# Waiting per token tile instead of once for all three, in VectorE's layer norm and top-1 search

## What was changed

In both places a single wait for all three results of the first group of instructions is replaced by three waits, one ahead of each instruction of the second group, each for its own tile's result. The instructions of VectorE that compute, their order and their signals stay as they are. `wait_apart` also waits for `gp_const` where the count is not a constant.

```diff
@@ layernorm
                 for t in range(RT):
                     dve.bn_stats(st[:, t, :], src[t]).then_inc(s[stat], 1)
-                wait_apart(dve, s[stat], n * RT + RT, s["gp_const"])
                 for t in range(RT):
+                    wait_apart(dve, s[stat], n * RT + t + 1, s["gp_const"])
                     dve.bn_aggr(mv[:, t, :], st[:, t, :]).then_inc(s[mean], 1)
@@ choose
                 for t in range(RT):
                     dve.max(top[:, t, :], logits[:, t, :]).then_inc(s["top_ok"], 1)
-                wait_apart(dve, s["top_ok"], e * RT + RT, s["gp_const"])
                 for t in range(RT):
+                    wait_apart(dve, s["top_ok"], e * RT + t + 1, s["gp_const"])
                     dve.max_index(top_i[:, t, :], top[:, t, :], logits[:, t, :]).then_inc(s["topi_ok"], 1)
```

## The program it belongs to

```python
# x: (64, 375, 128) f32; tok pools to 187 tokens per batch row
h = tok_mixer(x)                      # 4 recurrent tanh layers, mean, pooling by 2
h = h + attn(layernorm(h))            # 8 heads: softmax(x Q x^T) x V
xf = layernorm(h).reshape(-1, D)
logits = xf @ gate_w.T                # 8 experts
wts, idx = top_k(logits, 1)           # wts = softmax(wts) = 1
y = chosen expert's silu(xf w1) * (xf w3) @ w2
y = y + gelu(xf @ sw1.T) @ sw2.T
return h + y

def layernorm(x, eps=1e-5):
    m, v = mean(x, -1), var(x, -1)
    return (x - m) / sqrt(v + eps)
```

## Baseline

| | before |
|---|---|
| median, us (lowest to highest) | 1598.61 (1597.42 to 1599.26) |
| profiled execution, us | 1599.26 |
| its span, us | 1597.4 |
| mean granted TensorE clock | 0.995 |
| TensorE (PE) busy | 1556.4 us, 97% |
| VectorE (DVE) busy | 1048.7 us, 66% |
| ScalarE (ACT) busy | 934.5 us, 59% |
| GpSimd (POOL) busy | 915.6 us, 57% |
| statistics (L723), both norms | 43.2 us, 192 instructions |
| aggregates (L726), both norms | 20.1 us, 192 instructions |
| maxima (L772) | 9.5 us, 96 instructions |
| index search (L775), its two instructions together | 21.4 us, 192 instructions |

### Profiler output for the unedited kernel

How to read it: one execution, slowest core, us unless ns; L and a number is a source line. 1 busy time by engine, 2 the same in 40 slices (tenths; PEclk the granted TensorE clock), 3 DMA queues, 4 the chain that set the end, 5 groups by cost and what they waited for, 6 DMA issues and landing times. The chain is left out here.

```text
span 1597.4 us, 40261 instructions
## 1 busy us (share of the span) xinstructions
PE 1556.4 (97%) x11485; PEld 1293.0 (81%) x11486; DVE 1048.7 (66%) x2954; ACT 934.5 (59%) x2131; POOL 915.6 (57%) x1199
## 2 busy tenths in 40 slices
PE   6999999999999999999999999999999999999996
PEld 2688787787788787787887787887778789999996
DVE  2467777777777777777777777778410136777774
ACT  4566666666666666666666666665433335555553
POOL 6556666665666665666665666652477643444443
PEclk9999999999999999999999999999999999999998
DMA  3001001001001001001001001001454312222221
GB/s 126 11 20 36 26 26 35 24 29 34 24 24 34 24 29 34 24 24 34 24 29 34 24 24 34 25 21 56 135 169 151 119 60 69 70 70 74 70 67 41
DMA packets 82643, 79.47 MB, mean 50 GB/s; under 512 B 11816, under 2 KB 70828, under 8 KB 82448
## 3 DMA queue, kind: packets, MB, share of 16 engines
q1 hardware_dynamic: 72112, 58.70, 12.4%
q0 software_dynamic: 9888, 19.67, 3.6%
q10 hardware_dynamic: 576, 0.27, 0.1%
HBM read 46.22 MB, written 33.18 MB: 50 GB/s over the span
## 5 line engine op out<-in xcount | busy, mean ns | idle before, releaser
L477 POOL TENSOR_TENSOR sq<-xl 128x374 f32<-128x374 f32 x256 | 206.1, 809 | 227.8 <-ACT xl L590 227.1
L1062 PE MATMUL score_ps<-xnT,wide 128*128 128x187 f32 x1512 | 304.5, 324 | 0.0
L842 DVE TENSOR_REDUCE neg_max<-score_ps 128x2 f32<-128x374 f32 x378 | 205.2, 543 | 140.4 <-PE score_ps L1062 132.2
L1062 PEld LDWEIGHTS score_ps<-xnT,wide 128*128 128x128 f32 x1512 | 245.9, 190 | 38.6 <-issue 0.6
L1001 PE MATMUL side_ps<-sq,w_out_c 128*128 128x374 f32 x496 | 206.0, 497 | 6.7 <-POOL sq L477 6.5
L758 DVE COPY wide<-side_ps 128x384 f32<-128x384 f32 x256 | 142.0, 555 | 107.1 <-PE side_ps L1033 100.5
L590 ACT ACTIVATE xl<-side_ps,b_in_sb 128x374 f32<-128x374 f32 x248 | 142.1, 573 | 118.6 <-PE side_ps L1001 117.0
L529 POOL TENSOR_TENSOR z_sum<-z_sum,z 128x374 f32<-128x374 f32 x192 | 185.3, 977 | 41.7 <-ACT z L590 41.7
L590 ACT ACTIVATE z<-side_ps,b_out_sb 128x374 f32<-128x374 f32 x248 | 142.4, 574 | 99.7 <-PE side_ps L1001 98.8
L625 ACT ACTIVATE wide<-score_ps,neg_max 128x187 f32<-128x187 f32 x378 | 136.4, 414 | 42.5 <-DVE neg_max L842 42.5
L1001 PE MATMUL side_ps<-xl,w_in_sb 128*128 128x374 f32 x372 | 158.4, 508 | 0.3
(11 more groups left out here) (182 smaller groups left out, 3278.0 us busy)
## 6 DMA issues: line engine op xcount, KB each, us to landing
xin<-in_xT SPq DMA_DIRECT2D x32, 374.0 KB, 3.1
z<-sorted_rows SPq DMA_DIRECT2D x101, 66.0 KB, 1.8
z<-sorted_y SPq DMA_DIRECT2D x101, 64.0 KB, 1.9
h_store<-rows SPq DMA_DIRECT2D x32, 192.0 KB
xn2T_store<-xn2T SPq DMA_DIRECT2D x32, 192.0 KB, 1.9
sq<-xn2T_store SPq DMA_DIRECT2D x32, 192.0 KB, 2.9
wide<-in_w SPq DMA_DIRECT2D x16, 256.0 KB, 3.7
w_sb<-in_w SPq DMA_DIRECT2D x1, 2048.0 KB, 9.2
```

The costliest lines, as they stand in the source:

```text
L477: gp.tensor_tensor(sq[i][:, h, :], xl[i][:, h, :], xl[i][:, h, :], ALU.mult).then_inc(s["squared"], 1)
L842: dve.tensor_reduce(neg_max[:, n % 4, :], scores_in(c, n), AX.X, ALU.max, negate=True)\
L1062: v = pe.matmul(out[:, t, :], q, xnT[p][:, half * HALF:half * HALF + TOK], start=True, stop=True)
```

## A guess before measuring

The prediction took TensorE to bound the attention turns; savings and register waits on VectorE nearly cancel, leaving 0 to 1.6 us in all, forecast 0.4 us. It predicted 1599.0 us, between 1596.0 and 1603.0, within 0.2% at 0.80.

## Timing with the edit

The kernel now needs 3.5% more time.

The changed kernel takes 1655.74 us, the median of three runs (1650.00 to 1655.78), against 1598.61 us before: a ratio of 1.0347, 95% interval 1.0312 to 1.0382. It is 57 us slower, and the prediction of 1599.0 us with its range to 1603.0 us missed it by far.

The account below looks back on a forecast made before the run.

Parts of the forecast that it names:

- TensorE sets the pace and has no slack: In the 32 attention turns: TensorE busy 299.93 of 300 us and 33.99 of 34 us; VectorE mostly waits for its scores.
- two of three aggregates start under the statistics: Layer norms and index search: two aggregates overlap the statistics, saving 0.15 us per layer norm, some 0.1 us in the search.
- six more register waits per turn: Rolled attention turns: waits with counts from registers cost some 0.07 us each, six 0.4 us per turn if nothing hides them.
- 0.4 us either way: VectorE per turn of 34 us: savings and added waits cancel to between -0.4 and +0.4 us.
- the sum: Whole kernel: 0 to 0.05 us per turn reaches the end, 0 to 1.6 us in all, forecast 0.4 us.
- The strongest way to the other side: 24 rolled turns: dearer register waits hold score reductions back 0.25 us a turn, kernel takes 1605 us; slower given 0.15.

## Review

### Why the prediction was wrong

**The main cause.** VectorE's code comes in packets of 8192 bytes, one for each block of 128 instructions. The change put 22 more instructions (waits and their register arithmetic) into VectorE's rolled loop of 12 rounds, whose body grew from 243 to 265. The body starts on the last instruction of a block, so 257 instructions fit into three blocks, and 265 reach into a fourth. At each of the 11 jumps back VectorE then fetched its code again: 86 packets of the instruction queue in the place of 31, and a gap of 4.6 us before the first copy of the round, where the kernel before went on at once. Gap and packets came and went together in seven kernels: the four whose body reaches a fourth block have both, the three others neither. TensorE, which had no idle time in the loop, ran out of work: 11 waits of 28.5 us in all for a VectorE copy. With 16 idle instructions put ahead of the loop, and every per-tile wait kept, the changed kernel took 1598.89 us beside 1599.03 us of the kernel before; with 128 put there, which is a whole block, it took 1650.04 us. With 22 idle instructions in the loop of the kernel before, and no per-tile wait, it took 1653.42 us.

**Where the time goes in a round.** A round took 68.3 us before. The 11 rounds from branch to branch after it, sorted by the time that TensorE's clock was granted at 0.50 in them:

| time at clock 0.50 | rounds | length, us | over 68.3 us |
|---|---|---|---|
| none | 3 | 71.15 to 71.39 | 2.9 to 3.1 |
| 3.4 us | 4 | 72.39 to 72.75 | 4.1 to 4.4 |
| 6.8 us | 4 | 73.99 to 74.07 | 5.7 to 5.8 |

They sum to 800.3 us against 751.4 us, 48.8 us more, and the spans of the two profiled executions differ by 48.4 us: the loop holds all of it. The three rounds at full clock were 2.95 us longer on average; 11 times that, some 32 us, is put down to the fetches alone. The other 16 us came in the rounds with a lower clock, which was granted at 0.50 (1.2 GHz) for 41 us of these rounds and never fell in the loop of the kernel before. It fell right behind the idle stretches: TensorE was busy 1.35 of 3.10 us, and then had 6.80 us at 0.50. The timed executions are longer than the profiled one in the same manner: 1647.52 us at a mean clock of 0.983, 1650.00 at 0.980, 1655.74 at 0.976.

**Step: TensorE sets the pace and has no slack.** Right: before, it was idle for 0.01 us of a round of 68.35 us. It also means that a stall elsewhere goes to the end as far as work already handed over doesn't cover it: of a gap of 4.6 us some 3 us did.

**Step: two of three aggregates start under the statistics, which saves about 0.15 us per layer norm, and some 0.1 us in the index search.** Right in kind and nearly in size. In turns with constant counts, which have no register arithmetic, the first layer norm went from 1.01 to 0.89 us and the search from 0.84 to 0.70 us.

**Step: six more register waits per turn cost 0.07 us each where nothing hides them.** In part. In the rolled turns each layer norm was still shorter, by 0.12 and 0.13 us where two such waits at full price would have left 0.01 us; nearly all of their cost was hidden. The search stayed at 0.91 us in one turn of a round, which is the full price, and fell from 0.91 to 0.77 us in the other. VectorE so gained some 0.3 us a turn, inside the 0.4 us either way that was allowed. None of it reached the end: with the loop moved by 16 instructions the ratio to the kernel before was 0.9995, interval 0.9985 to 1.0004.

**The step that failed: the sum.** The prediction priced the added instructions only as time in which VectorE executes them (at most 0.4 us a turn, 0 to 1.6 us at the end). That they take room in a loop was a term put at nothing without a reason; it measured 4.6 us of VectorE at each jump back, and 57 us at the end. The strongest way to the other side that it gave, 1605 us from dearer register waits, had the direction, but another mechanism and a ninth of the size: 6 us against 57 us. That it came out on the slower side is no support for it. The page before held a hint that was not read: its two instruction queues moved 0.25 and 0.59 MB. At 8192 bytes for 128 instructions that is code for some 13,000, while 40261 were run; so the loops ran from held code, and the number of instructions in each loop was a thing to count.

**How much code is held.** The head of the loop ran 2.76 to 2.99 us behind the branch that jumps back to it, behind a packet, where it ran at 0.31 us before. The Trainium skill, page Runtime: NRT & Kernel Launch, section Instruction fetch mechanics, states that a taken branch whose target is not among the held pages forces a fetch of the target before execution goes on; the trace agrees. The body that no longer fits touches four packets of 8192 bytes, together 32 KiB. The same section of the Trainium skill gives 32 KiB for the store of most engines; the runs fit that, though none measures the store itself. It also gives two pages of 16 KiB, 256 instructions each. Here the measurement decides otherwise: packets came once per 128 instructions, and the loop was slow at both of two places 128 instructions apart (1655.74 and 1650.04 us), at one of which 265 instructions would touch only two such pages.

**What stays open.** That exactly four blocks are held, one of them fetched ahead, so that the first is gone when the fourth is entered, is the simplest account of these runs, in which three touched blocks never fetch and four always do; no run isolates it. That a fetch ahead, coming right before the one for the loop's head, makes the gap 5.5 us long where only two instructions lie in the fourth block is a reading of the packets' times too. Nor does a run separate the clock's share of the loss from the idle time that comes ahead of it. A body of between 266 and 384 instructions laid into three blocks was not tried. What the same fetch would cost on another engine was not tried either.

### What to carry to other kernels

Count the instructions that each engine has in a rolled loop, register arithmetic and second waits included, and look where the body begins: on VectorE here a body that touched three blocks of 128 instructions cost nothing, and one that touched four cost 4.6 to 5.5 us of VectorE per jump back. An "issue" gap that comes once per round, together with more packets on the instruction queue, is the sign of it; moving the loop by a few idle instructions took the whole loss away (from 1655.74 to 1598.89 us). When the engine that stalls feeds a TensorE without slack, count the clock too: a third of the loss in the profiled execution, 16 of 49 us, came in the rounds with a lower clock behind the idle stretch.

### What the runs showed of the hardware that was not expected

- VectorE's code came in packets of 8192 bytes, one per 128 instructions, some 0.6 us behind the entry into a block; a jump back to code no longer held was followed by two fetches in a row. The head of the loop, the last instruction of its block, ran some 2.5 to 2.7 us later than before, and the second instruction, which lies in the next block, 2.3 to 2.6 us behind it.
- A body that had two instructions in its fourth block (259) cost more than one that had eight there (265): 1666.83 against 1655.74 us, with gaps of 5.5 against 4.6 us.
- Idle stretches of TensorE of some 2.5 us in 71 us were followed in 8 of 11 rounds by 3.4 or 6.8 us at a granted clock of 0.50.
